# A chunk's statistics split over four places in VectorE's order, and the score steps half a step later

**Trace summary.** How to read it: one execution, slowest core, us unless ns; L and a number is a source line. 1 busy time by engine, 2 the same in 40 slices (tenths; PEclk the granted TensorE clock), 3 DMA queues, 4 the chain that set the end, 5 groups by cost and what they waited for, 6 DMA issues and landing times.

```text
span 1697.8 us, 46309 instructions
## 1 busy us (share of the span) xinstructions
PE 1299.7 (77%) x17856; PEld 959.3 (57%) x17856; DVE 1038.4 (61%) x3178; ACT 917.2 (54%) x2130; POOL 9.2 (1%) x18
## 2 busy tenths in 40 slices
PE   0106989888878887989798987898788888775447
PEld 0004757666657665757566655666566666543434
DVE  5453555666756765767576766676576767654554
ACT  2123777666656665666566665666566666432211
POOL 1000000000000000000000000000000000000000
PEclk9999999999989999999999999999999999865655
DMA  5784222212111212222221222121212120001024
GB/s 169 254 269 162 106 75 101 77 58 76 58 27 58 75 53 72 64 70 64 72 64 70 64 71 65 58 76 58 77 58 76 64 64 15 14 24 41 8 69 135
DMA packets 114428, 132.94 MB, mean 78 GB/s; under 512 B 76788, under 2 KB 100998, under 8 KB 109320
## 3 DMA queue, kind: packets, MB, share of 16 engines
q1 hardware_dynamic: 114184, 129.69, 24.1%
HBM read 107.11 MB, written 22.57 MB: 76 GB/s over the span
## 4 chain that ended last, share of the span: by engine, by line
PE 42%; DVE 22%; issue 10%; ACT 10%; DVEq 1%; SPq 0%; ACTq 0%; DMA 0%
PE bank L649 7%; PE bank L663 6%; PE bank L817 5%; PE bank L829 4%; PE bank L834 4%; PE bank L764 3%; DVE mneg L1289 3%; DVE hh L1218 2%; PE bank L673 2%; PE bank L714 2%; DVE pre L1353 2%; DVE pre L1355 2%; ACT probs L999 2%; DVE prod L1359 2%; PE bank L793 2%
## 5 line engine op out<-in xcount | busy, mean ns | idle before, releaser
L1034 ACT ACTIVATE gates<-pre 128x128 f32<-128x128 f32 x256 | 80.3, 314 | 269.1 <-DVE pre L1355 267.6
L649 PE MATMUL bank<-xs,wsel 128*128 128x256 f16 x1536 | 203.3, 273 | 7.4 <-ACT hh L949 7.4
L829 PE MATMUL bank<-hs,lstm_w 128*128 128x16 f16 x4096 | 143.8, 171 | 84.8 <-DVE hs L1366 51.9
L663 PE MATMUL bank<-hh,wsel 128*128 128x256 f16 x1536 | 206.3, 278 | 0.0
L829 PEld LDWEIGHTS bank<-hs,lstm_w 128*128 128x128 f16 x4096 | 132.9, 97 | 117.1 <-DVE hs L1366 68.5
L1289 DVE TENSOR_REDUCE mneg<-bank 128x2 f32<-128x512 f32 x256 | 168.6, 686 | 45.8 <-PE bank L729 45.8
L1353 DVE TENSOR_TENSOR pre<-bank,xw 128x128 f32<-128x128 f32 x256 | 74.1, 290 | 195.1 <-PE bank L834 192.2
L1218 DVE TENSOR_TENSOR hh<-sq,hh 128x512 f16<-128x512 f32 x192 | 132.1, 688 | 86.2 <-ACT hh L949 86.2
L999 ACT ACTIVATE probs<-bank 128x512 f32<-128x512 f32 x256 | 140.5, 592 | 66.0 <-PE bank L764 54.1
L663 PEld LDWEIGHTS bank<-hh,wsel 128*128 128x128 f16 x1536 | 138.9, 99 | 38.6 <-issue 22.6
L649 PEld LDWEIGHTS bank<-xs,wsel 128*128 128x128 f16 x1536 | 134.9, 97 | 42.9 <-issue 17.2
(11 more groups left out here) (192 smaller groups left out, 2047.6 us busy)
## 6 DMA issues: line engine op xcount, KB each, us to landing
wsel<-expert_blocks SPq DMA_DIRECT2D x32, 2053.0 KB, 8.0
hist<-in_ew SPq DMA_DIRECT2D x8, 1024.0 KB, 7.3
expert_blocks<-wsel SPq DMA_DIRECT2D x4, 2048.0 KB, 14.0
xt<-in_xT SPq DMA_DIRECT2D x24, 256.0 KB, 2.7
xr<-in_xL SPq DMA_DIRECT2D x16, 256.0 KB, 2.8
mixed<-an SPq DMA_DIRECT2D x16, 256.0 KB, 2.1
an<-mixed SPq DMA_DIRECT2D x256, 16.0 KB, 1.9
resid<-yb SPq DMA_DIRECT2D x16, 256.0 KB, 2.3
```

The lines of the kernel that those rows point to most:

```text
L649: ins = mm(bank[:, second * T:(second + 1) * T], w1[wp][:, c, ch * P:(ch + 1) * P], xs[:, xp, c, :], start=(second == 0 and k == 0 and c = ...
L663: ins = mm(y_bank[:, m * T:(m + 1) * T], w2[wp][:, ch, m * P:(m + 1) * P], hh[:, hp, ch, :], start=(ch == 0 and k == 0 and m == 0), stop=( ...
L829: mm(hb[:, g, 0:B], wl[1][1][:, cc, g * P:(g + 1) * P], last[:, 0, cc, prev, :], start=(g == 0 and cc == 0), stop=False, skip_group_check= ...
L1034: A(gates[:, 0:GC], pre[:], ACT.Tanh, scale=UN / 2).then_inc(s_sig, 1)
```

**Timings so far.**

| | before |
|---|---|
| time, median of 3 | 1699.83 us (1696.27 to 1702.05) |
| the profiled execution's own time | 1699.41 us |
| its span | 1697.8 us |
| PE busy | 1299.7 us (77%) |
| VectorE (DVE) busy | 1038.4 us (61%) |
| ScalarE (ACT) busy | 917.2 us (54%) |
| mean granted TensorE clock | 0.929 |
| chain that ended last, by engine | PE 42%, DVE 22%, issue 10%, ACT 10% |

**Reference program.**

```python
def step(carry, xw_t):                       # the LSTM, 256 times
    prev_h, prev_c = carry
    a = xw_t + prev_h @ Wh
    i, f, o = sigmoid of the first three quarters of a
    g = jnp.tanh(a[:, 3 * Hdim:])
    next_c = f * prev_c + i * g
    next_h = o * jnp.tanh(next_c)
...
m1 = x.mean(axis=1)                          # x here: the LSTM's output
m2 = (x * x).mean(axis=1)
losses = (einsum(m2, inv_var) - 2.0 * einsum(m1, disc_mu * inv_var) + const) / D
idx = jnp.argmin(losses, axis=0)             # adapter of the sample
out = x_in + base(x) + conv(up(relu(down(x))))
```

**Change tried.** The entry SM becomes four entries, one operation each: sum of h, square in place, sum of squares, addition into the running statistics. They move from half-step 28 to 29, 31, 32 and 34. The entry HI becomes two, one copy each, and moves from 29 to 41 and 47; the waits follow. TQ and TK go from half-steps 10 and 11 to 11 and 12, the copies out of their banks (TE) with them, and the score pairs SN and most of the MX, ST and EX entries about one half-step later. AH goes from 15 to 14, RS from 34 to 36, RE from 36 to 38. No operation of arithmetic is added or left out.

```diff
@@ -304,28 +304,29 @@
         FIRST = 9

         PE_AT = {
-            1: [("PVL",)], 3: [("ON",)], 4: [("QK", 0)], 5: [("QK", 1)], 7: [("V",)], 10: [("TQ", 0)], 11: [("TK",)],
-            13: [("SN", 0)], 15: [("SN", 1)], 16: [("AT",)], 17: [("SN", 2), ("PJ",)], 19: [("SN", 3)], 20: [("XW", 0)],
-            22: [("XW", 1), ("TR", 0)], 23: [("XW", 2)], 25: [("XW", 3), ("ST", 0)], 27: [("ST", 1)],
-            29: [("ST", 2), ("PV", 0)], 31: [("ST", 3)], 33: [("PV", 1), ("SN", 4)], 34: [("SN", 5), ("RS",)],
-            36: [("SN", 6)], 37: [("SN", 7)], 40: [("TR", 1)], 42: [("ST", 4)], 43: [("ST", 5)], 45: [("ST", 6)],
-            46: [("PV", 2)], 47: [("ST", 7)],
+            1: [("PVL",)], 3: [("ON",)], 4: [("QK", 0)], 5: [("QK", 1)], 7: [("V",)], 11: [("TQ", 0)], 12: [("TK",)],
+            14: [("SN", 0)], 16: [("SN", 1), ("AT",)], 17: [("PJ",)], 18: [("SN", 2)], 20: [("XW", 0), ("SN", 3)],
+            22: [("XW", 1)], 23: [("XW", 2), ("TR", 0)], 25: [("XW", 3)], 26: [("ST", 0)], 28: [("ST", 1)],
+            29: [("ST", 2)], 30: [("PV", 0)], 31: [("ST", 3)], 34: [("PV", 1), ("SN", 4)], 35: [("SN", 5)],
+            36: [("RS",)], 37: [("SN", 6)], 38: [("SN", 7)], 40: [("TR", 1)], 42: [("ST", 4)], 43: [("ST", 5)],
+            45: [("ST", 6)], 46: [("PV", 2)], 47: [("ST", 7)],
         }
         ACT_AT = {
             0: [("EXL", 14), ("EXL", 15), ("YE", 2)], 2: [("OEL",)], 7: [("RH", 0)], 9: [("VE",), ("RH", 1)],
-            11: [("TE", "q", 0)], 12: [("TE", "q", 1), ("TE", "k", 0)], 13: [("TE", "k", 1)], 14: [("XB",)],
-            16: [("YE", 0)], 17: [("AE",)], 21: [("XE", 0)], 22: [("TE", "r", 0)], 23: [("XE", 1)], 24: [("XE", 2)],
-            26: [("XE", 3), ("EX", 0), ("EX", 1)], 28: [("EX", 2), ("EX", 3)], 30: [("EX", 4), ("EX", 5)],
-            32: [("EX", 6), ("EX", 7), ("YE", 1)], 34: [("OE",)], 36: [("RE",)], 41: [("TE", "r", 1)],
+            12: [("TE", "q", 0), ("TE", "q", 1)], 13: [("TE", "k", 0), ("TE", "k", 1)], 14: [("XB",)],
+            16: [("YE", 0)], 17: [("AE",)], 21: [("XE", 0)], 23: [("XE", 1)], 24: [("XE", 2), ("TE", "r", 0)],
+            26: [("XE", 3)], 27: [("EX", 0), ("EX", 1)], 29: [("EX", 2), ("EX", 3)], 30: [("EX", 4), ("EX", 5)],
+            32: [("EX", 6), ("EX", 7), ("YE", 1)], 35: [("OE",)], 38: [("RE",)], 41: [("TE", "r", 1)],
             43: [("EX", 8), ("EX", 9)], 44: [("EX", 10), ("EX", 11)], 46: [("EX", 12), ("EX", 13)],
         }
         DVE_AT = {
             1: [("AC", 2)], 2: [("CA",)], 4: [("OA", 0), ("OA", 1)], 5: [("RO", 0, 0), ("RO", 0, 1), ("RO", 0, 2)],
             6: [("RO", 0, 3)], 7: [("RO", 0, 4), ("RL", 0), ("RO", 1, 0)], 8: [("RO", 1, 1), ("RO", 1, 2), ("RO", 1, 3)],
-            9: [("RO", 1, 4)], 10: [("RL", 1)], 14: [("MX", 0), ("MX", 1)], 15: [("AH",)], 16: [("MX", 2), ("MX", 3)],
-            18: [("MX", 4), ("MX", 5), ("PX", 0)], 19: [("PX", 1), ("PX", 2)], 20: [("MX", 6), ("MX", 7)], 21: [("MN", 0)],
-            28: [("SM",)], 29: [("HI",)], 34: [("MX", 8), ("MX", 9), ("AC", 1)], 35: [("MX", 10), ("MX", 11)],
-            37: [("MX", 12), ("MX", 13)], 38: [("MX", 14), ("MX", 15)], 39: [("MN", 1)], 43: [("CX", 0)], 44: [("CX", 1)],
+            9: [("RO", 1, 4)], 10: [("RL", 1)], 14: [("AH",)], 15: [("MX", 0), ("MX", 1)], 17: [("MX", 2), ("MX", 3)],
+            18: [("PX", 0)], 19: [("PX", 1), ("PX", 2), ("MX", 4), ("MX", 5)], 21: [("MX", 6), ("MX", 7)], 22: [("MN", 0)],
+            29: [("SM", 0)], 31: [("SM", 1)], 32: [("SM", 2)], 34: [("SM", 3), ("AC", 1)], 35: [("MX", 8), ("MX", 9)],
+            36: [("MX", 10), ("MX", 11)], 38: [("MX", 12), ("MX", 13)], 39: [("MX", 14), ("MX", 15), ("MN", 1)],
+            41: [("HI", 0)], 43: [("CX", 0)], 44: [("CX", 1)], 47: [("HI", 1)],
         }
         for j in range(3):
             for g in range(GROUPS):
@@ -907,7 +908,7 @@
                                      fold[wp], start=(tt == 0 and k == 0), stop=(k == 2), skip_group_check=True)
                     ins.then_inc(s_fo, 1)

-            pe.wait_ge(s_hist, B)
+            pe.wait_ge(s_hist, 2 * B)
             adapter_body(0)
             with pe.Fori(1, B // 2) as i:
                 adapter_body(i)
@@ -1372,23 +1373,26 @@
                     V.tensor_tensor(hs[:, xp, 1, :, s, :], hs_f[:, xp, s], hs[:, xp, 0, :, s, :], ALU.subtract).then_inc(s_h, 1)

             def finish(step, b, par):
+                kind, k = step
                 r = b - 3
-                dve.wait_ge(s_hq, LT * r + LT)
-                dve.wait_ge(s_h, LT * r + LT + 1)
-                if step[0] == "HI":
-                    for n in range(2):
-                        ins = V.tensor_copy(hist[:, n, :, :, bass.ds(LT * r, LT)],
-                                            hs[:, 1 - par, n].rearrange("p c t b -> p c b t"))
-                    ins.then_inc(s_hist, 1)
-                    dve.wait_ge(s_hist, r + 1)
-                else:
-                    h_f = hs_f[:, 1 - par]
-                    by_t = h_f.rearrange("p t c b -> p (c b) t")
+                h_f = hs_f[:, 1 - par]
+                by_t = h_f.rearrange("p t c b -> p (c b) t")
+                if kind == "HI":
+                    dve.wait_ge(s_h, LT * r + LT + 1)
+                    V.tensor_copy(hist[:, k, :, :, bass.ds(LT * r, LT)], hs[:, 1 - par, k].rearrange("p c t b -> p c b t")
+                                  ).then_inc(s_hist, 1)
+                    if k == 1:
+                        dve.wait_ge(s_hist, 2 * r + 2)
+                elif k == 0:
+                    dve.wait_ge(s_hq, LT * r + LT)
                     V.tensor_reduce(stat[:, 0, :], by_t, AX.X, ALU.add).then_inc(s_sm, 1)
+                elif k == 1:
                     dve.wait_ge(s_sm, 4 * r + 1)
                     V.tensor_tensor(h_f, h_f, h_f, ALU.mult).then_inc(s_sm, 1)
+                elif k == 2:
                     dve.wait_ge(s_sm, 4 * r + 2)
                     V.tensor_reduce(stat[:, 1, :], by_t, AX.X, ALU.add).then_inc(s_sm, 1)
+                else:
                     dve.wait_ge(s_sm, 4 * r + 3)
                     V.tensor_tensor(stat[:, 2:4, :], stat[:, 2:4, :], stat[:, 0:2, :], ALU.add).then_inc(s_sm, 1)

```

**Outcome.** New time over old: 0.9962, so close to no change.

The kernel after took 1689.94 us (median of 11 runs, 1687.88 to 1694.83), the kernel before 1696.64 us on the same chip: ratio 0.9962, 95% interval 0.9949 to 0.9974. On a second chip it was 1689.78 to 1692.56 us, ratio 0.9988 (0.9977 to 0.9999). That is a gain of 7 and 3 us, where 17 were forecast.

A forecast was written before the change was run, and what follows sets the result against it. PE, working in order with short waits, was taken to bound the kernel where the change acts. 1700 - 16 (statistics) - 10 (transposes) + 9 (delayed cells) = 1683 us, between 1664 and 1701 in 8 of 10 cases.

The forecast's parts named there:

- the statistics: Between LA and LC: splitting SM, mostly behind LH, removes PE's wait for exponentials before PV; 16 of 23.8 us saved.
- the transposes: At TQ: one more half-step of expert matmuls ahead covers most of the wait for q and k; some 10 us saved.
- cells delayed by row maxima: MX pairs now ahead of LA delay cells; PE's waits for h grow about 0.7 us a block, 9 us in all.
- The score steps: Attention's steps moved later: 10 us saved at the transposes less 9 us of new waits for h.
- the way to the other side: Maxima ahead of LA cost 36 us over 13 blocks against 26 gained: 1710 us; chance of slower by over 0.3%: 0.14.

**Why the prediction had the direction right and the size wrong.**

The forecast was 1683 us, 17 less than before: 16 from the statistics, 10 from the transposes one half-step later, less 9 for cells delayed by row maxima. Measured on two chips the change gave 6.7 and 2.8 us (1696.64 to 1689.94, 1692.56 to 1689.78).

- **The main cause.** The change is a gain and a loss that nearly cancel. (A block is one turn of the main loop, with 16 cells of the LSTM in it; h is the LSTM's state, and a cell's first matmuls, the recurrent ones, wait for it. Sums over 13 blocks are blocks 3 to 15.) The split statistics alone, with every score step where it was, took 1674.56 us where the kernel before took 1692.56: 18.0 us gained. The moved score steps (and the few steps moved with them) on top of that took it to 1689.78: 15.2 us lost. With the statistics whole, the moved score steps cost 27.3 us (1719.84). Most of what they cost is not waiting but matmuls at half clock.
- **The statistics, forecast 16 us: right in mechanism, near in size.** In one piece (3 us between VectorE's first and second part of a cell) they held up ScalarE's tanh, the exponentials behind it and TensorE (PE) ahead of PV, the product with v, 1.7 us a block. Split, PE's wait there fell from 22.5 to 0.3 us over 13 blocks. The forecast left a third of that wait standing; the wait went whole, and some of the gain went back through the clock (mean clocks of the runs 0.925 to 0.934, before 0.934 to 0.939). The two errors offset each other, which is luck.
- **The score steps, forecast 1 us gained (10 less 9): this is the step that failed. They lost 15.2 us.** The main thing missing is the clock, which the forecast put at nothing. From the trace of the split statistics alone to that of the whole change, 13 blocks grew by 14.4 us: PE's idle time by 2.3, and the time in which the same matmuls keep it busy by 12.1, as TensorE ran at half clock (1.2 for 2.4 GHz) more often. By the mean clocks of all runs on that chip, an estimate, 9 us of the loss are the clock's and 7 are not.
- **The two terms of that step.** PE's wait for the rotated q and k ahead of the transposes fell by 8.6 us in the 13 blocks of the kernel after against the kernel before, near the forecast's 10. Its wait for h grew by 8.2 us (4.9 to 13.1), near the 9, but not for the reason given: 0.50 us a block of it stand ahead of a cell whose activations come late on ScalarE, behind exponentials that wait for PV, which the change put behind the cell before. Behind the row maxima that now stand ahead of a cell's first part, such a wait grew at one place only, by 1.6 us in all, and with the statistics alone, where those maxima had not moved, by as much. That this number came out was luck. For the same reason the way to the other side, 36 us for those maxima, did not happen.
- **Waits that the forecast did not name.** Row maxima MX 8 and 9 moved behind the last operation of a cell, and so behind ScalarE's table load of 1.28 us; the score pair SN 5 then waits 1.60 us for them instead of 0.99, and a cell's recurrent matmuls follow it at once. With other matmuls (the residual step RS) put in that wait, the kernel took 1671.54 us against 1696.63 for the kernel before on that chip, ratio 0.9853. The pair SN 2, with a wait of its own, had stood between the transposes of the attention's output and the projection; behind the projection, it leaves PE waiting 1.02 us a block for ScalarE's copy of the transposed output, where two waits of 0.74 and 0.18 us stood before. With that copy put ahead of three other operations, the wait was 0.46 us and the kernel took 1674.16 us, 15.6 less.
- **The clock.** From before to after, 13 blocks became 17.2 us shorter at full clock (length less the time lost at half clock, 1122.8 to 1105.6), and the time lost at half clock rose by 12.0 us (25.6 to 37.6). The falls go with the place of a wait: where PE waits 1.6 to 2.2 us right ahead of a cell's recurrent matmuls, the clock fell just behind in 6 and 8 of 13 blocks (SN 5, two traces of the kernel after) and in 13 of 13 (the transposed scores ST 2, statistics whole with moved scores). With the first wait filled it fell there in none, and with the statistics split it fell in none behind ST 2. A wait of 1.9 to 2.0 us ahead of the transposes in the kernel before, with 2.5 us of other matmuls between it and the next cell, had none behind it. How long PE waits in all does not tell it: of all these kernels the one with the lowest clock (0.917) was idle as long as the kernel before (163.9 and 164.3 us in the 13 blocks).

Open: why a wait right ahead of a cell is followed by half clock and one elsewhere is not, since no run changed the matmuls behind a wait alone; why it falls in some blocks and not in others with the same wait; and why the statistics alone lose more at the loop's edge. With the wait of SN 5 filled, five falls came one pair later, behind SN 7's wait of 1.25 us, and no run filled that one. The trace of the kernel before is from another chip than those of the statistics and the score steps alone, where its mean clock was higher (0.934 to 0.939 against 0.929 in the trace).

**What to carry to other kernels.**

Before a step is moved in an engine's order, ask what it stands in front of as well as what it waits for: a matmul group of 0.4 us with its own wait may be all that hides a copy on another engine. Test a change of two parts part by part; here one part alone was worth 18 us and both together 3 to 7. Set PE's busy time beside its idle time: here the same matmuls took 14 us longer after the change, which no list of waits shows. A wait of PE can cost more than its length. In this kernel waits right ahead of a cell's recurrent matmuls were followed by a fall of the clock (1.7 us a fall), so such a wait is the first to fill.

**What the runs showed of the hardware.**

A fall of the granted clock to half cost 1.7 us of full-clock time within a block and 3.4 or 5.1 at the loop's edge, and the falls stand at places that repeat from block to block. A change of order that left PE's time at full clock as it was (1121.9 against 1122.8 us) made the kernel 27 us slower through them alone. An operation of 1.0 us on VectorE was free in one place: taken out of the stretch, it left 1.46 us of idle time, since the operation behind it waited for ScalarE's table load.
